# Second attention's mixing: single-precision exponentials as the moving operand, values in column groups

## The diff under test

The exponentials stay in single precision and become the moving operand. The values, in single precision, are the stationary one: 32 columns a head (8 values, a one, zeros), so that the heads h % 4 = 0 to 3 write partitions 0, 32, 64 and 96 of the output. A head's product has 256 columns for the first key tile and 128 for the second. The splitting of exponentials and of values goes away. The context of an image comes out transposed; VectorE copies it, TensorE turns it back in two single-precision transposes, and VectorE divides it. The mixing still trails the scores by one unit's exponential (products of n-1 behind the scores of n+2), and the transposes of an image are issued inside the next one. The larger value tile is cleared by GpSimd in the projection block. The core of the diff:

```diff
-        vv = c.sb("a1_vv", [P, NT, H, HD1], F32, s)
-        vp = c.sb("a1_vp", [P, NT, H, VW], BF16, s)
+        vv = c.sb("a1_vv", [P, NT, GROUPS * (COLS + VW)], F32, s)
...
+        def columns_of(t, h):
+
+            first = h // 4 * COLS + h % 4 * 32
+            return vv[:, t, first:first + 32]
...
-                        pool.memset(vp[:, :, :, VW - 1:VW], 1.0).then_inc(cleared, 1)
+                        pool.memset(vv[:], 0.0).then_inc(cleared, 1)
                         pool.wait_ge(cleared, 3)
+                        for u in range(GROUPS):
+                            pool.memset(own(0, NT, HD1, VW)[:, :, u], 1.0).then_inc(cleared, 1)
+                        pool.wait_ge(cleared, 3 + GROUPS)
...
-                                    act.activation(vv[:, 4 * i:4 * i + 4],
-                                                   pq[:, n % 4, 0:4 * DK].rearrange("p (t h d) -> p t h d", t=4, h=H),
-                                                   ACT.Identity, scale=vscale).then_inc(vkept, 1)
+                                    act.wait_ge(cleared, 3)
+                                    src = pq[:, n % 4, 0:4 * DK].rearrange("p (t u j d) -> p t u j d", t=4, u=GROUPS, j=4)
+                                    for u in range(GROUPS):
+                                        last = act.activation(own(4 * i, 4 * i + 4, 0, HD1)[:, :, u], src[:, :, u],
+                                                              ACT.Identity, scale=vscale)
+                                    last.then_inc(vkept, 1)
...
-                            def cast_v(r):
-
-                                act.wait_ge(less, r)
-                                act.activation(vp[:, :, :, r * HD1:(r + 1) * HD1], vv[:], ACT.Copy).then_inc(cast, 1)
...
-                            def less_v(r):
-                                pool.wait_ge(cast, r + 1)
-                                nc.gpsimd.tensor_tensor(vv[:], vv[:], vp[:, :, :, r * HD1:(r + 1) * HD1], ALU.subtract)\
-                                  .then_inc(less, 1)
...
-                        def mix(i, n):
-                            pe.wait_ge(lowered[n % 4], i * 2 + n // 4 + 1)
-                            if n % 4 == 0:
-                                pe.wait_ge(copied, i * 2 + n // 4 + 1)
-                            if n % 2 == 0:
-                                pe.wait_ge(taken[n // 2 % 2], i * 2 + n // 4)
-                            for hh in range(HG):
-                                h = HG * (n % 4) + hh
-                                for qt in range(2):
-                                    first = (qt * 6 + h % 6) * VW
-                                    for kt in range(qt + 1):
-                                        blk = qt if kt == 0 else 2
-                                        for r in range(2):
-                                            last = nc.tensor.matmul(
-                                                pc[:, n // 2 % 2, first:first + VW],
-                                                hl[:, n % 4, r, hh, blk * P:(blk + 1) * P],
-                                                vnow[:, n // 4, kt, h, :],
-                                                start=(kt == 0 and r == 0), stop=(kt == qt and r == 1))
-                            last.then_inc(mixed[n % 4], 1)
...
+                        def mix(n):
+
+                            img = n // UNITS
+                            pe.wait_ge(raised[n % 2], n // 2 + 1)
+                            if n % UNITS == 0 and img >= 2:
+                                pe.wait_ge(taken, 2 * (img - 1))
+                            for kt in range(2):
+                                for hh in range(HG):
+                                    h = HG * (n % UNITS) + hh
+                                    r0 = 32 * (h % 4)
+                                    last = nc.tensor.matmul(pc[r0:r0 + 32, img % 2, 0, kt * P:S],
+                                                            columns_of(2 * img + kt, h),
+                                                            e[:, n % 4, hh, 2 * kt * P:(2 + kt) * P],
+                                                            start=(kt == 0 and h < 4), stop=(kt == 1 and h >= H - 4))
+                            last.then_inc(mixed, 1)
+
+                        def turn_context(img):
+                            pe.wait_ge(copied, img + 1)
+                            for t in range(2):
+                                last = nc.tensor.transpose(pc[:, img % 2, 1, t * P:(t + 1) * P],
+                                                           flat[:, img % 2, t * P:(t + 1) * P], c.ident[:])
+                            last.then_inc(turned, 1)
+
+                        score(0)
+                        score(1)
+                        for n in range(UNITS * B):
+                            if n + 2 < UNITS * B:
+                                score(n + 2)
+                            if n > 0:
+                                mix(n - 1)
+                            if n % UNITS == 1 and n > UNITS:
+                                turn_context(n // UNITS - 1)
+                        mix(UNITS * B - 1)
+                        turn_context(B - 1)
...
-                                act.activation(e[:, n % 4], pb[:, j, :, 0:3 * P], ACT.Exp, scale=sscale).then_inc(raised[j], 1)
-                                if n % 4:
-                                    act.wait_ge(raised[j], i * 4 + n // 2 + 1)
-                                    act.wait_ge(mixed[n % 4], i * 2 + n // 4)
-                                    act.activation(hl[:, n % 4, 0], e[:, n % 4], ACT.Copy, scale=LIFT)\
-                                       .then_inc(high[1], 1)
...
+                        scale = act.alloc_register("a1_scale")
+                        act.reg_load(scale, sscale[0:1, :].bitcast(I32))
+                        for n in range(UNITS * B):
+                            act.wait_ge(scored, n + 1)
+                            if n >= 4:
+                                act.wait_ge(mixed, n - 3)
+                            act.activation(e[:, n % 4], pb[:, n % 2, :, 0:3 * P], ACT.Exp, scale=scale)\
+                               .then_inc(raised[n % 2], 1)
...
-                        def split_low(i, n):
-                            if n % 4:
-                                dve.wait_ge(high[1], i * 6 + 3 * (n // 4) + n % 4)
-                            else:
-                                dve.wait_ge(high[0], i * 2 + n // 4 + 1)
-                            v.scalar_tensor_tensor(hl[:, n % 4, 1], e[:, n % 4], LIFT, hl[:, n % 4, 0],
-                                                   ALU.mult, ALU.subtract).then_inc(lowered[n % 4], 1)
...
+                        for img in range(B):
+                            j = img % 2
+                            dve.wait_ge(mixed, UNITS * (img + 1))
+                            v.tensor_copy(flat[:, j, :], pc[:, j, 0, :]).then_inc(copied, 1)
+                            dve.wait_ge(turned, img + 1)
+                            rows_of = pc[:, j, 1, :].rearrange("p (t j x) -> p t j x", t=2, j=4)[:, :, :, 0:GROUPS * VW]\
+                                .rearrange("p t j (u d) -> p t j u d", u=GROUPS)
+                            for t in range(2):
+                                last = v.reciprocal(inv[:, j, t], rows_of[:, t, :, :, HD1])
+                            last.then_inc(inverted, 1)
+                            dve.wait_ge(inverted, img + 1)
+                            for t in range(2):
+                                v.tensor_tensor(cx[:, 2 * img + t].rearrange("p (u j) d -> p j u d", j=4),
+                                                rows_of[:, t, :, :, 0:HD1],
+                                                inv[:, j, t].unsqueeze(3).to_broadcast([P, 4, GROUPS, HD1]),
+                                                ALU.mult).then_inc(taken, 1)
+                        dve.wait_ge(taken, 2 * B)
```

More of the change, by code:

```diff
@@ L2761, in attention1 @@
     KS = PARTS * HD1
-    VW = PARTS * HD1 + 1
+    VW = HD1 + 1
+    COLS = 4 * 32
     XS, DOWN, ROW = 4096.0, 2.0 ** -22, float(2 ** 15)
@@ L2768, in attention1, with own @@
     with ExitStack() as s:
-        vv = c.sb("a1_vv", [P, NT, H, HD1], F32, s)
-        vp = c.sb("a1_vp", [P, NT, H, VW], BF16, s)
+        vv = c.sb("a1_vv", [P, NT, GROUPS * (COLS + VW)], F32, s)
         cx = c.sb("a1_cx", [P, NT, H, HD1], F32, s)
         halves = Halves(c, a, scratch, s)
+        def columns_of(t, h):
+            first = h // 4 * COLS + h % 4 * 32
+            return vv[:, t, first:first + 32]
+        def own(t0, t1, d0, d1):
+            return vv[:, t0:t1, :].rearrange("p t (u x) -> p t u x", u=GROUPS)[:, :, :, 0:COLS]\
+                .rearrange("p t u (j x) -> p t u j x", j=4)[:, :, :, :, d0:d1]
         with ExitStack() as s1:
@@ L3036, in attention1 @@
                     pa = c.ps("a1_pa", [P, 2, 4, 512], F32, s3)
```

(80 more changed lines are left out.)

## The computation

```python
# hidden_states: (b, s, D) = 2048 tokens in 8 images of 256 here; H = 12 heads, HD = 8
qkv = hidden_states @ W_attn + b_attn
q, k, v = jnp.split(qkv, 3, axis=-1)
q = q @ P_q
k = k @ P_k
v = v @ P_v
scores = jnp.einsum('bhqd,bhkd->bhqk', qh, kh) / jnp.sqrt(jnp.float32(HD))
scores = scores * causal + -10000.0 * (1.0 - causal)
weights = jax.nn.softmax(scores, axis=-1)
ctx = jnp.einsum('bhqk,bhkd->bhqd', weights, vh)
out = ctx @ W_back
out = out @ W_proj + b_proj
```

## The kernel as it stood

| | |
|---|---|
| median time (range of 3) | 991.69 us (990.14 to 994.79) |
| profiled execution, span | 992.2 us |
| TensorE products busy, whole span | 726.5 us (73%) |
| TensorE weight loads busy | 534.0 us (54%) |
| VectorE busy | 696.7 us (70%) |
| ScalarE busy | 672.9 us (68%) |
| GpSimd busy | 345.5 us (35%) |

### One profiled run, no edit

How to read it: one execution, slowest core, us unless ns; L and a number is a source line. 1 busy time by engine, 2 the same in 40 slices (tenths; PEclk the granted TensorE clock), 3 DMA queues, 4 the chain that set the end, 5 groups by cost and what they waited for, 6 DMA issues and landing times. The chain is left out here.

```text
span 992.2 us, 19112 instructions
## 1 busy us (share of the span) xinstructions
PE 726.5 (73%) x7022; PEld 534.0 (54%) x7023; DVE 696.7 (70%) x1406; ACT 672.9 (68%) x1236; POOL 345.5 (35%) x265
## 2 busy tenths in 40 slices
PE   2693661452696748999997488867775898999985
PEld 1562330221475424599997444324444467999984
DVE  3588989999598888654453476986988874554543
ACT  1578947999697858755554279568993761767664
POOL 6720920000000000468775424680000202577763
PEclk9786555555698757999999789555557899999999
DMA  6446770000221319534333466370002952243332
GB/s 190 137 84 190 210 219 10 8 17 0 72 79 57 130 52 327 170 46 60 60 52 50 97 258 227 135 289 35 3 1 81 343 208 72 42 60 56 56 45 33
DMA packets 61397, 105.71 MB, mean 107 GB/s; under 512 B 9705, under 2 KB 43196, under 8 KB 61068
## 3 DMA queue, kind: packets, MB, share of 16 engines
q1 hardware_dynamic: 44940, 88.21, 26.9%
q0 software_dynamic: 16384, 16.53, 10.9%
HBM read 76.84 MB, written 27.87 MB: 106 GB/s over the span
## 5 line engine op out<-in xcount | busy, mean ns | idle before, releaser
L2383 DVE COPY m_xgT<-m_px 128x768 f16<-128x768 f16 (+1 forms) x46 | 22.9, 497 | 120.3 <-PE m_px L2228 116.3
L2350 ACT ACTIVATE m_pu<-m_pu,m_b,m_unit 128x256 f32<-128x256 f32 (+1 forms) x138 | 63.7, 509 | 57.4 <-PE m_pu L2260 55.9
L2391 DVE SCALAR_TENSOR_TENSOR m_hT<-m_pu,m_unit,m_hT 128x512 f16<-128x512 f32 (+1 forms) x138 | 85.8, 663 | 17.5 <-ACT m_hT L2343 17.4
L1140 ACT ACTIVATE a_ex<-m_pieces,a_nb 128x256 bf16<-128x256 f16 x192 | 94.3, 494 | 5.4 <-DVE a_nb L1166 5.4
L977 PE MATMUL a_pp<-a_room 16*128 16x256 bf16 x240 | 55.9, 412 | 41.6 <-DVE m_pieces L1154 31.8
L2354 ACT ACTIVATE m_pu<-m_pu,m_unit 128x512 f32<-128x512 f32 (+1 forms) x69 | 41.1, 596 | 65.1 <-PE m_pu L2260 65.1
L2343 ACT ACTIVATE m_hT<-m_pu,m_unit 128x512 f16<-128x512 f32 (+1 forms) x138 | 81.5, 635 | 0.0
L2194 POOL DMA_INDIRECT m_xg<-xn_d,m_token x70 | 69.8, 997 | 30.7 <-issue 20.6
L2202 POOL DMA_INDIRECT out_h<-m_yo,m_token x39 | 62.1, 1592 | 39.4 <-DVE m_yo L2401 27.9
L2202 POOL DMA_INDIRECT h_d<-m_yo,m_token x39 | 62.0, 1591 | 38.0 <-DVE m_yo L2401 21.4
L2260 PE MATMUL m_pu<-m_xgT,m_w 128*128 128x256 f16 (+1 forms) x690 | 69.7, 260 | 1.3 <-DVE m_xgT L2383 1.3
(11 more groups left out here) (495 smaller groups left out, 1877.6 us busy)
## 6 DMA issues: line engine op xcount, KB each, us to landing
m_pieces<-in_m_w SPq DMA_DIRECT2D x11, 768.0 KB, 5.3
a_early_w<-in_m_w SPq DMA_DIRECT2D x10, 768.0 KB, 5.4
hv_raw<-in_m_w SPq DMA_DIRECT2D x8, 768.0 KB, 5.8
w1h_d<-hv_parts SPq DMA_DIRECT2D x8, 768.0 KB, 4.1
m_w<-w1h_d SPq DMA_DIRECT2D x8, 768.0 KB, 9.1
m_pieces<-in_m_w SPq DMA_DIRECT2D x8, 576.0 KB, 6.1
a_room<-in_m_w SPq DMA_DIRECT2D x8, 576.0 KB, 3.7
hv_raw<-in_m_w SPq DMA_DIRECT2D x8, 576.0 KB, 5.5
```

The costliest lines, as they stand in the source:

```text
L1140: last = act.activation(ex[:, n % 2, r], v16t[:, n, r, :], ACT.Exp, bias=nbt[:, n, r:r + 1], scale=scale, accum_out=sumst[:, n, r:r + 1])
L2350: act.activation(pu[:, u, n, q * w:(q + 1) * w], pu[:, u, n, q * w:(q + 1) * w], ACT.Relu, bias=b1[:, bass.ds(e * FC + 2 * n + q, 1)], sca ...
L2391: last = v.scalar_tensor_tensor(hT[:, u, 1, third], pu[:, u, n, 0:2 * w], unit[:, 1:2], hT[:, u, 0, third], ALU.mult, ALU.subtract)
```

## On the chip

Change in run time: -1.5%.

| | before | after |
|---|---|---|
| median time (range) | 991.88 us (990.14 to 994.79) | 978.10 us (976.77 to 979.61) |
| ratio after/before | | 0.9849, 95% interval 0.9824 to 0.9874 |
| profiled execution, span | 992.2 us | 977.6 us |

A forecast was written before the change was run, and what follows sets the result against it. TensorE was to bound the mixing stage at full clock: 32 units make 56 us, start and tail add 2, so the stage falls about 14 from 71.80; 2 more come elsewhere, giving 976 us, range 962 to 1006.

The forecast's parts named there:

- The bound moves from ScalarE to TensorE, at 32 units: Second attention's mixing block: ScalarE falls from about 2.1 to 1.21 us a unit, TensorE becomes the bound, 32 units make 56 us.
- A unit (three heads of one image) takes TensorE 1.75 us: Mixing block at full clock: scores and mask about 0.7 us, single-precision products of the values 1.05 us.
- an overlap of two: Mixing block's value products: column groups expected to overlap as row groups do, taking 2.1 us serial to 1.05.
- Start and tail of the block add 2 us: Mixing block: copy, transposes and division at start and tail add 2 us to the units' 56.
- TensorE-bound work brings the full clock: Mixing block: clock goes from 0.50 to 1.00, as after 746.9 us with TensorE busy throughout on single-precision work.
- 3.4 us a unit for that case: Mixing block with clock staying 0.50: 1.32 + 2.1 us a unit, stage 110, kernel about 1029 us; slower by over 0.5%: 0.24.
- The splitting of the values that disappears and a warm output projection give 2 us more: Outside the mixing block: value splitting gone from ScalarE and GpSimd, and an output projection starting warm, save 2 us.

## Review

### Why the prediction was right, and where it missed

The forecast was 976 us and the kernel took 978.1, faster by 1.5%. The main cause is that ScalarE's 16-bit copies and VectorE's low parts, which bound the mixing block of the kernel before, are gone. With the splitting of the exponentials left out of the old kernel, so that TensorE multiplied the high part alone, it took 963.4 us against 993.0, and the block 42.6 us against 72.7. The change keeps about half of that: its single-precision products make TensorE the new bound, and the block takes 55.7 us. With ScalarE's copies alone put back into the changed kernel the block took 65.0 us and the kernel 990.0. So the copies account for 9.3 of the block's 17.0 us; how the other 7.7 divide among VectorE's low parts, an exponential shorter by 0.08 us a unit and the higher clock, no run took apart.

- *The bound moves from ScalarE to TensorE, at 32 units.* Right. ScalarE spent 64.3 us in the old block and 36.2 in the new one, where it waits 15.7 us for TensorE, which is busy 10.00 of 10.00 us in the middle of the block.
- *A unit (three heads of one image) takes TensorE 1.75 us.* It took 1.48. Scores and mask at full clock were as forecast (0.70). The products were the term that was mis-sized: 1.05 us had been forecast, from 2.1 us one after another and an overlap of two taken over from the score products, which lie in different row groups. They took 0.78. With all heads of a unit in one column group the products took 2.07 us and the kernel 1017.8; so the serial price was right and the overlap of three groups is 2.65. The row groups' factor had been read as 0.96 us of serial time over their busy time, 0.50; start to start they took 0.43, which would have given 0.96 / 0.43 = 2.2. The Trainium skill's page "TensorE: Matmul & The Clock Gate", section "Measured speedup vs the span model", has 2.38 for three column tiles of 32 with 512 columns streamed; this trace, with single precision and 128 or 256 columns, is somewhat above it.
- *Start and tail of the block add 2 us.* Mis-sized: the block takes 55.7 us where 32 units of 1.48 are 47.4. Of the other 8.3 us, 3.4 go to the start at half clock, which the forecast sum (56 for the units and 2) did not hold, 2.6 to turning seven images' contexts back between units, and 2.3 to the tail. Against the forecast the units saved 32 x 0.27 = 8.6 us, and this took 6.3 of it back.
- *TensorE-bound work brings the full clock.* Right, after 8 us at half clock. A unit at half clock took 2.62 us, so that 32 of them would be 84 us, more than the old block's 72.7: by this estimate the clock decided the direction. The forecast of 3.4 us a unit for that case was too high by the same overlap. But single precision is not what it takes: with 16-bit products only, in the old kernel without the splitting, the clock rose as well, and with ScalarE's copies back in the changed kernel it stayed at 1.00 with TensorE busy 8.79 of 10 us.
- *The splitting of the values that disappears and a warm output projection give 2 us more.* This step failed. The maxima block did gain 3.8 us: in the three variants of the changed kernel, all without the value splitting, it took 50.1 to 50.7 us, and in the old kernel without the exponentials' splitting, which keeps it, 53.2. But the projections lost 6.3 us, for the larger value tile has to be cleared, and the forecast had put no price on that, though the trace of the kernel before showed a VectorE operation stretched from 0.17 to 1.24 us beside another clearing. GpSimd clears the value tile in 5.58 us, and VectorE's normalisations beside it took 6.32 us in place of 1.48; TensorE waits for them. With the clearing held back past them they took 1.25 us, though a later VectorE instruction then stalled to its end, 4.54 us in place of 0.17, and the kernel took 975.4. The output projection gained nothing, 11.9 us before and 12.3 after to its last statistics: in the block's tail TensorE was busy 0.44 us of 2.30, and the clock fell to 0.51 just as the projection began.

So the block fell by 17.0 us where 14 were forecast, and the rest of the attention lost about 2.9 (6.3 - 3.8 + 0.4) where 2 were to be won. That the total came within about 2 us is in part luck: cheap products, a dearer start and tail, and the clearing's stall happened to offset each other.

What remains open: about 1.5 us of the projections' loss, beyond the 4.8 of the stall, which no run took apart. ScalarE's value writes, in 12 pieces of 0.41 us where there were 4 of 0.60, are a candidate.

### What to carry to other kernels

Find the engine whose work a change takes away from the bound, and then price the engine that gets the new work, at both levels of its clock: here 1.48 us a unit at full clock won and 2.62, by the estimate above, would have lost. Put small stationary operands with 32 columns in different column groups, one behind the other: here a unit's products took 0.78 us so and 2.07 in one group. And look at what a bigger tile costs outside the block that uses it: its clearing on GpSimd, idle by the profile, stopped VectorE at the head of another block.

### What the runs showed of the hardware

- In these traces a VectorE scalar operation that starts beside a GpSimd clearing lasts to the end of the clearing and isn't just slowed: 4.54 us for 4 elements a partition beside a clearing of 5.58, 1.24 us for the same operation beside one of 1.80, and 0.17 us with none. Of four normalisations that took 6.32 us the first alone took 5.24. The batch-norm aggregation that ran beside the clearing of 5.58 kept its 0.38 us. The Trainium skill's "GPSIMD Engine Reference", section "1. Specifications", says that GpSimd's interfaces to SBUF are shared with VectorE, with contention for VectorE instructions in a two-port mode or with two SBUF inputs. The trace agrees in that some instructions are stopped and others are not; in which mode they ran it does not show.
- ScalarE's exponential of 128 x 1,152 took 1.208 us with its scale in a tile and 1.130 us with the scale in a register. In the changed kernel's block ScalarE waits for TensorE, so nothing was gained by it.
- A unit's six single-precision products, in three column groups, ran 2.65 times as fast as in one group (0.78 us and 2.07).
